# Where four rotation tables are loaded, where part of an output map is computed, and which stage turns the last keys, in a perceiver block on eight cores

**Profiler page.** The page is one execution under the profiler, slowest core; times in us unless marked ns, Lnnn a source line. Parts: engine busy times, 40 slices in busy tenths (PEclk is TensorE's granted clock), DMA queues, the critical chain, the costliest instruction groups (busy, mean ns, idle before and its releaser), DMA issues. The chain is left out here.

```text
span 467.8 us, 8140 instructions; the slowest of 8 cores (463.4 to 467.8 us)
## 1 busy us (share of the span) xinstructions
PE 410.9 (88%) x2853; PEld 313.1 (67%) x2853; DVE 294.3 (63%) x644; ACT 211.7 (45%) x588; POOL 162.9 (35%) x166
## 2 busy tenths in 40 slices
PE   1199998986978998997999999999999997869996
PEld 1165443334745666665878999988999886647985
DVE  3236767774798585862367778777777778534242
ACT  0334433334645474751356454555655552526432
POOL 1026777740292002000164465446444334320000
PEclk9999899986797999999999999999999999999999
DMA  7905110004800000000500050003003000000001
GB/s 223 276 6 213 46 35 0 2 0 138 294 5 3 1 1 0 3 1 0 203 1 0 2 204 0 1 15 152 2 0 120 1 2 0 1 1 1 2 0 45
DMA packets 6155, 23.41 MB, mean 50 GB/s; under 512 B 2031, under 2 KB 3748, under 8 KB 5092
## 3 DMA queue, kind: packets, MB, share of 16 engines
q1 hardware_dynamic: 5428, 22.64, 14.1%
q10 hardware_dynamic: 688, 0.26, 0.2%
HBM read 22.37 MB, written 0.52 MB: 49 GB/s over the span
## 5 line engine op out<-in xcount | busy, mean ns | idle before, releaser
L817 POOL TENSOR_TENSOR group_low<-staging,group_high 128x512 fp32r<-128x512 f32 (+1 forms) x18 | 33.2, 1860 | 37.5 <-ACT group_high L1085 37.5
L288 PE MATMUL q_big_ps<-q_q_full,staging 128*96 128x512 f32 x64 | 33.1, 642 | 3.8 <-DVE q_straight L377 3.0
L505 PE MATMUL a_weight_ps<-ident,a_weights 128*86 128x128 f32 x192 | 30.2, 299 | 6.4 <-DVE a_weights_t L623 6.4
L561 ACT ACTIVATE a_weights<-a_score_ps,a_peak 128x257 f32<-128x257 f32 x64 | 29.6, 469 | 10.6 <-DVE a_peak L618 10.5
L377 DVE TENSOR_TENSOR q_straight<-q_big_ps,q_crossed 96x512 f32<-96x512 f32 x32 | 20.5, 680 | 19.3 <-POOL q_crossed L249 19.2
L69 PE MATMUL s_vg_ps<-group_low,rows_high 128*128 128x512 f32 x64 | 28.0, 438 | 1.9 <-ACT s_values L1051 1.8
L505 PEld LDWEIGHTS a_weight_ps<-ident,a_weights 128*86 128x86 f32 x192 | 21.2, 131 | 12.6 <-issue 10.6
L635 DVE TENSOR_SCALAR a_weights<-a_weights,a_inverse 128x257 f32<-128x257 f32 x64 | 27.9, 477 | 1.1
L618 DVE TENSOR_REDUCE a_peak<-a_score_ps 128x2 f32<-128x514 f32 x32 | 21.9, 686 | 10.3 <-PE a_score_ps L494 10.3
L1016 ACT ACTIVATE s_prob<-s_ok 128x256 f32<-128x256 f32 x16 | 6.7, 417 | 47.0 <-DVE s_ok L1146 47.0
L1187 DVE RECIPROCAL s_inv_z<-s_s_ps 128x256 f32<-128x256 f32 x16 | 27.9, 1746 | 0.0
(11 more groups left out here) (253 smaller groups left out, 1176.8 us busy)
## 6 DMA issues: line engine op xcount, KB each, us to landing
staging<-in_slot_w SPq DMA_DIRECT2D x4, 2304.0 KB, 11.2
staging<-in_wq SPq DMA_DIRECT2D x4, 512.0 KB, 5.2
fold_w<-in_xwo_t SPq DMA_DIRECT2D x1, 2048.0 KB, 8.3
staging<-in_ffn_a SPq DMA_DIRECT2D x1, 1856.0 KB, 7.8
staging<-in_wkq SPq DMA_DIRECT2D x4, 384.0 KB, 6.1
staging<-in_ffn_b SPq DMA_DIRECT2D x1, 1344.0 KB, 5.9
staging<-in_ctx SPq DMA_DIRECT2D x2, 576.0 KB, 13.4
fold_w<-in_fold SPq DMA_DIRECT2D x1, 1024.0 KB, 11.1
```

The source lines that it names most:

```text
L288: last = pe.matmul(big_ps[h % 2][0:QC, c, :], wkq_raw[k % 2][:, j, c * QC:(c + 1) * QC], q_full[h % 2][:, :], start=True, stop=True)
L505: last = pe.transpose(weight_ps[0:LN, e, c * P:(c + 1) * P], weights[u % NW][:, e, c * LN:(c + 1) * LN], ident[:, :])
L561: last = act.activation(weights[u % NW][:, e, 0:L], score_ps[u % 2][:, e, 0:L], ACT.Exp, bias=peak[:, u % NW, e:e + 1], accum_out=total[:, ...
L817: pool.tensor_tensor(low, part_of(staging[m % 2], part), high.bitcast(F32), ALU.subtract).then_inc(low_ready[part], 1)
```

**Old kernel.**

- time, median of 3 (lowest to highest): 472.02 us (471.62 to 472.59)
- the profiled execution: its time, its span: 469.88 us, 467.8 us
- spans of the eight cores: 463.4 to 467.8 us
- TensorE, VectorE, ScalarE, GpSimd busy: 88%, 63%, 45%, 35% of the span
- `make_queries`: 0 to about 108 us of the span
- DMA share in 0 to 12, 12 to 24, 24 to 36 us: 0.73, 0.91, 0.01
- GpSimd: sine product of one head (L249); one rotation of keys (L394 to L399): 2.36 us; 1.01 + 0.60 + 0.59 + 1.00 us

**Computes.**

```python
x = x + xattn(layernorm(x), ctx_512)         # x 128x32x256, ctx 128x257x64
# xattn, 16 heads of 128, latent sizes 192 (queries) and 64 (keys)
q_hk  = (hidden_q @ Wq.T).reshape(B, S, H, K)
q_big = einsum('bshk,hkq->bshq', q_hk, w_kc_q)
q_big = q_big * cos_q + rotate_half(q_big) * sin_q
kv_r  = kv_c * cos_k + rotate_half(kv_c) * sin_k
q_r   = einsum('bshq,hqr->bhsr', q_big, W_qr)
k_r   = einsum('bld,hdr->bhlr', kv_r, W_kr)
attn  = softmax(einsum('bhsr,bhlr->bhsl', q_r, k_r))
ctx_c = einsum('bhsl,bld->bhsd', attn, kv_r)
out   = einsum('bhsd,hkd->bhsk', ctx_c, w_kc_kv) @ Wo.T   # w_kc_kv and Wo folded into one map
```

**Modification.** The two query tables are issued by SyncE between the first second-product weights and the second first-product weights, the two key tables behind the fold weights; ScalarE issues none and no longer waits for the last rows. The quarters of the output map stand ahead of the second product in their step, and the first two of them no longer wait for the turned heads. Six of the eight key rotations stay; the other two are done by GpSimd at the start of `attend`, and the load of the second slot group waits for them. With the same constant (`EARLY = 6`) heads 13 and 15 go from VectorE's sine product to the way of the even heads.

```diff
+EARLY = 6
-        own = range(1, H, 2)
-        keys_at = {t: t // 2 for t in range(0, H, 2)}
+        own = range(1, 2 * EARLY, 2)
+        keys_at = {t: t // 2 for t in range(0, 2 * EARLY, 2)}
...
             load_wq(0)
             load_wkq(0)
+            for n in ("cos_q", "sin_q"):
+                sp.dma_start(rotation[n][:], w[n]).then_inc(rotation_loaded, 16)
             load_wq(1)
             sp.dma_start(fold_w[:, 0:NP * (CQ + CD)], w["fold"]).then_inc(s["g_loaded"], 16)
+            for n in ("cos_k", "sin_k"):
+                sp.dma_start(rotation[n][:], w[n]).then_inc(rotation_loaded, 16)
...
             act.dma_start(e_sb["b1"][:, :], w["b1"]).then_inc(s["b1_loaded"], 16)
-            act.wait_ge(x_loaded[NT - 1], 16)
-            for n, to in rotation.items():
-                act.dma_start(to[:], w[n]).then_inc(rotation_loaded, 16)
...
+                for n in quarters_at.get(t, ()):          # now ahead of the second product
+                    pe.wait_ge(s["o_loaded"], 32)
+                    pe.wait_ge(s["q_ready"], H)
+                    if n > 1:
+                        pe.wait_ge(s["turned_ready"], H - 1)
...
                 if at(2) is not None:
...
-                for n in quarters_at.get(t, ()):          # was last in the step
-                    pe.wait_ge(s["o_loaded"], 32)
-                    pe.wait_ge(s["q_ready"], H)
-                    pe.wait_ge(s["turned_ready"], H - 1)
...
# attend
             for n in range(2):
+                if n == 1:
+                    sp.wait_ge(s["keys_ready"], B // KB - EARLY)
                 sp.dma_start(staging[n], w["slot_w"][n]).then_inc(group_loaded[n], 16)
...
                     until(pe, s["added"], max(u - 8, 0) // (NJ * BT))
+                    until(pe, s["keys_ready"], b // KB + 1 - EARLY)
...
         def _(pool):
+            for n in range(B // KB - EARLY):
+                rotate_keys(pool, s, raw, turning, rotation, keys, (EARLY + n) * KB, n)
             pool.wait_ge(group_loaded[0], 16)
```

More of the change, by code:

```diff
@@ L279, in step @@
                     last.then_inc(s["q_done"], 1)
+                for n in quarters_at.get(t, ()):
[3 more added lines that the diff above has]
+                        pe.wait_ge(s["turned_ready"], H - 1)
+                    wo = fold_w[:, :].rearrange("k (h d) -> k h d", h=H)
+                    for h in range(n * HQ, (n + 1) * HQ):
+                        e, k = h % 2, (h - n * HQ) // 2
+                        last = pe.matmul(quarter_ps[n][e * CD:(e + 1) * CD, k * D:(k + 1) * D], wkv[:, h, :], wo[:, h, :], start=True, stop=True)
+                    last.then_inc(s["omap_folded"], 1)
                 if at(2) is not None:
@@ L317, in step @@
                     last.then_inc(s["query_done"], 1)
-                for n in quarters_at.get(t, ()):
-                    pe.wait_ge(s["o_loaded"], 32)
-                    pe.wait_ge(s["q_ready"], H)
-                    pe.wait_ge(s["turned_ready"], H - 1)
[L323 to L327, removed]
             over_heads(step)
@@ L399, in rotate_keys, with attend @@
     pool.tensor_tensor(keys[:, mine, :, :], direct, swap, ALU.add).then_inc(s["keys_ready"], 1)
-def attend(nc, sem, w, x_sb, queries, keys, omap, ident, mask, stats, moments, rstd, minus_half, rows_split, staging, split, e_sb):
+def attend(nc, sem, w, x_sb, queries, keys, rotation, raw, turning, omap, ident, mask, stats, moments, rstd, minus_half, rows_split, staging, split, e_sb):
     NJ = NP // 4
@@ L435, in attend @@
                  "others_loaded", "wo_scaled", "moments_ready", "eps_added", "rstd_done", "rows_ready", "rows_turned", "rows_high_ready",
-                 "rows_low_ready", "cost_ready", "bias_ready", "cleared", "part_high_ready")
+                 "rows_low_ready", "cost_ready", "bias_ready", "cleared", "part_high_ready", "direct_ready", "swapped", "keys_ready")
         group_loaded = [sem(f"a_group_loaded{n}") for n in range(2)]
@@ L1479, in perceiver_block @@
                 split = [[sb(f"group0_{half}", [P, GROUP_COLUMNS], F32R, first_split, side="right") for half in ("high", "low")]]
-                attend(nc, sem, w, x_sb, queries, keys, omap, ident, mask, stats, moments, rstd, minus_half,
+                attend(nc, sem, w, x_sb, queries, keys, rotation, raw, turning, omap, ident, mask, stats, moments, rstd, minus_half,
                        rows_split, staging, split[0], expert_sb)
```

**After the run.** Faster: a run takes 2.9% less time than it did.

The changed kernel takes 459.55 us in the median (the lowest execution 457.77), against 472.16 us before on the same chip: a ratio of 0.9709, 95% interval 0.9664 to 0.9755, which is 11.6 to 15.9 us less. The profiled execution took 459.59 us, 10.3 us less than the profiled one before, and its slowest core, core 0, spans 457.6 us.

The account below looks back on a forecast made before the run. The prediction took the kernel's start to be bound by ScalarE, held in its own DMA issues, not by data. Its terms, 8.5 us at the start plus 2 us from the quarters, gave 10.5 us less: 461.5 us, range 457.5 to 466.5.

Parts of the forecast that it names:

- ScalarE is held in its own DMA issues, and freeing it brings the first product 8.5 us forward: Kernel start: without its table issues ScalarE splits the weights at about 9 us; first product near 12.8 instead of 21.36 us.
- The pipeline behind it waits on engines, not on loads: After the first product: later work waits on engines, so nearly all of the 8.5 us gained at the start stays.
- The two quarters fill a wait of 2.13 us ahead of the last second product: 2 us: End of query stage: two output map quarters, 1.89 us, fill TensorE's 2.13 us idle gap; about 2 us less.
- Heads 13 and 15 and the two key rotations: zero: Query stage and cross attention: the heads' new way and two rotations moved to GpSimd, about 6.4 us, change the time by zero.
- The rival, a gain lost at the start: the tables block SyncE as they blocked ScalarE: Start: SyncE blocked, loads some 9 us later, no gain; head 15 adds 2 us: 474 us; chance of slower 0.03.

**Why the prediction was right, and where its steps missed.**

The prediction was 461.5 us, 10.5 us less, from two terms; measured were 459.55 us and 11.6 to 15.9 us less. Direction and main cause held, and the time lies in its range; of the steps, one was too small and one stood on the wrong mechanism, so that the nearness of the sum is in part luck.

*ScalarE is held in its own DMA issues, and freeing it brings the first product 8.5 us forward.* This is the main cause. In the kernel before, the issue of one 24 KB table held ScalarE for 6.9 to 8.9 us, from about 7 us into the run, although the first weights landed at about 7.8 us. Behind it came the next table's issue and the load of an activation table, which in the changed kernel is done at 1.64 us:

```profile
14.32 1.83 ACTq L194 DMA_DIRECT2D sin_q<-in_sin_q  x1
...
16.18 1.28 ACT L197 ACT_TABLE_LOAD   x1 [16.18 <-issue]
```

In the changed kernel the first product starts at 13.1 us in the mean of the eight cores instead of 22.6, 9.5 us earlier. With this part of the change alone the kernel took 462.99 us, ratio 0.9792. The term was taken from core 0, whose first product came at 21.4 us, the earliest of all; on the others it came at 22.0 to 23.8 us. On core 0 the first product now comes at 12.74 us, where 12.8 was forecast; over the cores the size was off by 1 us for that reason: the start of a chain that all cores run was read from one core.

*The pipeline behind it waits on engines, not on loads.* This held in the changed kernel, where the first rotation, at 21.38 us on core 0, waits for ScalarE's copy and for no table. It was less safe than it sounded. With the tables on the same queue but behind all other first loads, ScalarE was just as free and the first product just as early, and yet the kernel took 466.7 us: the first rotation waited for a table until 25.23 us, and half of the gain was gone. Freeing ScalarE and landing the tables in time are both needed, and the place between the weights is worth 3.7 us by the medians (466.7 against 462.99), 4.5 us by the ratios (0.9888 against 0.9792).

*The two quarters fill a wait of 2.13 us ahead of the last second product: 2 us.* In the mean of the cores the stage behind the first product got 1.7 us shorter, near the 2 us, but the mechanism was not this, so the size is luck; in device time the quarters and keys without the tables' move gave 3.5 us, and where the rest of that lies the profiles do not show. With the tables moved and the wait left in, a core that kept its full clock took 8.98 us from the last second product to the end of the stage; with the wait filled, 8.74 us, and that product came no earlier. The time of the moved quarters comes back as a wait of 1.27 us for VectorE's last rotation. What the filled wait really takes away is what came after it on some cores: TensorE had stood idle for 2.1 us, its granted clock over the 8 us around was 0.79 instead of 1.00, for a part the lower of its two levels, 1.2 GHz, and the same end took 10.62 us. In the kernel before, cores 0, 2 and 3 paid this (3.2 to 3.5 us for a product that takes 1.93 on the other cores), and these were the last three to come to cross attention. The prediction took the 3.20 us of the product as they stood and did not ask why it was so long.

The Trainium skill, "TensorE: Matmul & The Clock Gate", section "What's actually happening", says that the throttled clock is the default and that activity releases it. The traces agree with it in part: after the same wait of 2.1 us one core fell to 0.79 in those 8 us and another stayed at 1.00.

*Heads 13 and 15 and the two key rotations: zero.* With tables and quarters moved, leaving the keys and heads where they were gave 457.93 us, ratio 0.9704 against 0.9709: nothing on top of the quarters. Without the quarters they took 460.48 us against 462.99 for the tables alone, with overlapping intervals: they shorten the same wait (to 1.00 us), after which no core lost clock, and so reach for the same gain. The two rotations in cross attention ended 9.2 us before GpSimd's next work could begin on core 0 (7.6 to 12.9 us on the eight cores), so they cost nothing there.

*The rival, a gain lost at the start: the tables block SyncE as they blocked ScalarE.* The prediction named this as its strongest rival, and half of it came true. SyncE is held for 5.4 us in the changed kernel, but the query tables are already in the queue by then, ahead of the second weights, and the rest lands in time.

Not accounted for by code: core 0 of the kernel before shows a granted clock of 0.82 from 48 to 64 us, which no other profiled kernel shows; by core 0's rows the way from the first product to the last second product is 1.4 us shorter after. How much of the 1.7 us behind the first product is this and not the change stays open. And in the profiled execution core 0 gave 1.7 us back in cross attention at a lower clock (0.77 instead of 0.83), while the mean of all cores gave back 0.1.

**What to carry to other kernels.**

An engine that computes should not issue DMAs late in a burst of large loads: here one issue held ScalarE for 6.9 to 8.9 us, where most took about 0.4 us. In the profile this is a long row of the engine's queue. Let an idle engine issue them, and place small tables by when they are needed, ahead of the bulk that is needed later; being off the computing engine is half of it. When a wait of TensorE is filled, ask first what ends last after it, and look at the products behind the wait on every core: where they are longer than their like (3.20 us against 1.93 here), the wait costs clock, and that is the gain. And read the start of a chain on all cores before its gain is added up.

**What the runs showed of the hardware.**

How long an issue is held is not set by its size or its engine: 24 KB took 6.94 us on ScalarE when issued at 7.35 us, 0.94 us on the same queue when issued at 2.48 us, and on core 0 SyncE was held for 4.9 us by one issue at 7.55 us (with the tables last on its queue) and for 5.4 us by two at 7.21 us (in the changed kernel). Nor does the time of the run alone set it: with the tables issued early by ScalarE, SyncE's issue at 7.57 us took 0.51 us, though the same loads had been issued by then. In each case the held issue is that of a table, or of a context load that follows the tables of the keys in its queue; whether the tables are the reason, no run here shows. During the hold in the kernel before the 16 DMA engines were full with the other queue. From the DMA view of the kernel before, 8 to 14 us (packets, MB, share of 16 engines; q1 is SyncE's, q10 ScalarE's):

```profile
q1 hardware_dynamic: 381, 1.93, 100.0%
q10 hardware_dynamic: 18, 0.01, 0.7%
```

Nor does an early place on a queue of its own bring small tables home early: issued by 4.1 us on ScalarE's queue, the last landed near 27 us on core 0 (22.9 to 25.8 us on the three other cores that waited for it), later than when they rode in SyncE's queue between the weights (before 21.4 us on core 0). The Trainium skill, "DMA: Bandwidth & Descriptors", section "Issuing engines are not separate DMA queues", says that DMAs of all issuing engines run on the same 16 engines and interleave, and that issuing from several saves only the issue time, usually a small one. The traces agree with the first: the two lines above have packets of both queues in the same 6 us. The issue time was not small here, 8.8 us on ScalarE for two tables of 24 KB.
